# A graph network's slot placement in 300 columns instead of 500, one merged count matmul, and attribute products read from PSUM

**Profiler page.** The page is one execution under the profiler, slowest core; times in us unless marked ns, Lnnn a source line. Parts: engine busy times, 40 slices in busy tenths (PEclk is TensorE's granted clock), DMA queues, the critical chain, the costliest instruction groups (busy, mean ns, idle before and its releaser), DMA issues.

```text
span 3609.8 us, 49106 instructions
## 1 busy us (share of the span) xinstructions
PE 2936.7 (81%) x16338; PEld 2346.3 (65%) x16338; DVE 2001.4 (55%) x6739; ACT 1064.6 (29%) x1751; POOL 1556.9 (43%) x1641
## 2 busy tenths in 40 slices
PE   6778888889775898877997799887997767777647
PEld 2556555556465897677997699877997544444435
DVE  5444555444537776765773867534774645455514
ACT  2445555555333112341004400142001223222201
POOL 1444555543011663003650066202662677777760
PEclk9989999999888999999999999999997888888867
DMA  6111111111285663377767777677772122222221
GB/s 234 40 39 37 41 41 41 41 41 26 62 263 175 176 175 100 119 253 226 234 198 231 250 223 233 184 251 230 233 220 56 44 51 54 53 51 53 48 47 24
DMA packets 229114, 460.27 MB, mean 128 GB/s; under 512 B 40681, under 2 KB 95337, under 8 KB 228396
## 3 DMA queue, kind: packets, MB, share of 16 engines
q0 software_dynamic: 76992, 217.59, 22.2%
q1 hardware_dynamic: 151924, 240.14, 20.7%
HBM read 309.93 MB, written 147.65 MB: 127 GB/s over the span
## 4 chain that ended last, share of the span: by engine, by line
PE 54%; DMA 13%; POOL 12%; issue 8%; DVE 5%; another core or an unknown queue 4%; ACT 3%; SPq 0%; DVEq 0%; ACTq 0%; POOLq 0%
PE ps L731 20%; DMA chunks<-xs 12%; POOL gmsg L495 12%; PE ps L580 10%; PE ps L717 5%; PE ps L600 3%; PE ps L706 2%; PE ps L605 2%; PE ps L608 2%; ACT xs L1000 2%; PE ps L750 1%; PE ps L765 1%; PE ps L899 1%; PE ps L666 1%
## 5 line engine op out<-in xcount | busy, mean ns | idle before, releaser
L495 POOL DMA_INDIRECT rec<-chunks,idx x596 | 581.6, 976 | 961.2 <-DMA chunks<-xs 645.3
L731 PE MATMUL ps<-dhot,rec 128*128 128x168 f32 x4768 | 721.1, 312 | 63.8 <-DMA rec<-chunks,idx 24.5
L731 PEld LDWEIGHTS ps<-dhot,rec 128*128 128x128 f32 x4768 | 699.6, 193 | 84.0 <-issue 52.1
L1494 DVE TENSOR_SCALAR dhot<-iota,dcode 128x168 f32<-128x168 f32 x2384 | 568.0, 306 | 194.4 <-PE ps L731 126.0
L495 POOL DMA_INDIRECT gmsg<-gcn_rows,gcn_idx x500 | 547.0, 1094 | 266.4 <-issue 146.6
L706 PE MATMUL ps<-hrow,shot 126*128 126x128 f32 x4000 | 514.8, 290 | 180.3 <-ACT xs L1000 140.0
L706 PEld LDWEIGHTS ps<-hrow,shot 126*128 126x128 f32 x4000 | 490.3, 203 | 204.6 <-ACT xs L1000 162.3
L495 POOL DMA_INDIRECT msg<-messages,idx_buf x416 | 397.0, 954 | 471.2 <-ACT idx_buf L964 347.8
L580 PE MATMUL ps<-big,lane1h 128*128 128x500 f32 x848 | 391.4, 606 | 44.8 <-issue 44.3
L1000 ACT ACTIVATE xs<-ps 128x512 f32<-128x512 f32 x500 | 290.0, 597 | 422.4 <-DMA chunks<-xs 317.0
L1479 DVE TENSOR_SCALAR shot<-srow,lane_no 126x512 f32<-126x512 uint8 x500 | 237.9, 486 | 310.2 <-PE ps L706 246.2
(11 more groups left out here) (239 smaller groups left out, 2868.7 us busy)
## 6 DMA issues: line engine op xcount, KB each, us to landing
chunks<-xs SPq DMA_DIRECT2D x375, 256.0 KB, 4.6
tmp<-inverse_counts SPq DMA_DIRECT2D x36, 1008.0 KB
chunks<-xs SPq DMA_DIRECT2D x125, 258.0 KB, 4.4
srow<-lanes_of_slots SPq DMA_DIRECT2D x100, 320.0 KB, 4.3
messages<-big SPq DMA_DIRECT2D x25, 504.0 KB
rec<-chunks,idx POOLq DMA_INDIRECT x596
gmsg<-gcn_rows,gcn_idx POOLq DMA_INDIRECT x500
msg<-messages,idx_buf POOLq DMA_INDIRECT x416
```

The lines of the kernel that those rows point to most:

```text
L495: eng.indirect_dma_start(buf, None, table, bass.IndirectOffsetOnAxis(ap=index, axis=0)).then_inc(sem, 16)
L731: last = mm(ps[:, 4 + i % 2, (v % 3) * WT:(v % 3 + 1) * WT], rec[:, v % RS, j * P:(j + 1) * P], dhot[:, v % DS, j * WT:(j + 1) * WT], star ...
L1494: last = vec.tensor_scalar(dhot[:, v % DS, j * WT:(j + 1) * WT], iota[:, 0:WT], dcode[:, v, j:j + 1], None, ALU.is_equal)
```

**Starting point.**

| what | value |
|---|---|
| median of three executions | 3587.39 us (3586.8 to 3609.68) |
| the profiled execution: own time / span | 3611.55 us / 3609.8 us |
| busy over the span: TensorE, VectorE, ScalarE, GpSimd | 81%, 55%, 29%, 43% |
| chain that ended last, whole span | TensorE 54%, DMA 13%, GpSimd 12% |
| the same between 500 and 600 us | place (L580) 49.1%, issue 14.2%, counts (L608 and L605) 11.8% and 10.3%, message sums (L600) 10.7% |
| the same between 2900 and 2970 us | gathers of GpSimd (L495) 78.8%, issue 21.3% |

**Computes.**

```python
# 1. two rounds: per edge type a 128x128 transform of the sender, summed at the receiver, then a GRU cell
trans = jnp.einsum('nh,tdh->tnd', h, edge_W[l])
agg = jax.ops.segment_sum(trans[edge_type, src], dst, num_segments=num_nodes)
h = jax.nn.relu(_gru_cell(agg, h, ...))
# 2. three layers: mean per edge type at the receiver
msg = xw[etype, src] * norm[:, None]
h = res + jax.nn.relu(jax.nn.relu(segment_sum(msg, dst) + x @ root + bias))
# 3. one convolution summed at the sender, weighted by the sender's out-degree
msgs = deg_inv_sqrt[row] * deg_inv_sqrt[col] * x[col]
agg = jax.ops.segment_sum(msgs, row) @ W.T + b
# 4. edge attributes (16 per edge) averaged at receiver and at sender, then a two-layer MLP
out = jnp.concatenate([x, rec_attr, sent_attr], axis=1)
```

**Modification.** The slot columns are ordered by the rank's upper part first (five ranges of 512 ranks, 100 columns each) and by block second, so that an edge group touches a window of three ranges, 300 columns; the window moves twice, after 5 and 8 of 13 passes. ScalarE's two steps and the place matmul take 300 columns instead of 500. The sender-block one-hot is written a second time, beside type and attributes, into a tile of 56 columns, and one set of eight matmuls makes both counts. Slot chunks are visited in the new order. In the last network the block one-hot is written to PSUM and read from there, and one instruction makes the 400 product columns of a tile. The check that every edge has a slot is now a count.

```diff
+QCOLS = 4 * TB
+NEAR = 3 * QCOLS
+SEGMENTS = ((0, 5), (5, 8), (8, PASSES))
...
-DST_ROWS, SRC_ROWS, SB_ROWS = slice(32, 32 + TC), slice(64, 64 + A), slice(64, 64 + TB)
+DST_ROWS, SRC_ROWS, SB_ROWS = slice(96, 96 + TC), slice(32, 32 + A), slice(64, 64 + TB)
+TYPE_ROWS, COUNT_ROWS = slice(96, 96 + T), slice(64, 96 + TC)
+MC, MT = 32 + TC, 32
...
-            big = one("big", [P, 2, 4096])
+            big = one("big", [P, 2, G * NEAR])
...
-            mark = one("mark", [P, SUB, G * TC])
+            mark = one("mark", [P, SUB, G, MC])
...
+        def near_passes():
+
+            for at, (p0, p1) in enumerate(SEGMENTS):
+                ends_here = at < len(SEGMENTS) - 1
+                yield p0, p1 - ends_here, [at] * SUB
+                if ends_here:
+                    yield p1 - 1, p1, [at] * (SUB - 1) + [at + 1]
+
+        def gcn_tile(n):
+
+            r = n % (4 * QS)
+            return r // 4 * QCOLS + n // (4 * QS) * 4 + r % 4
...
-                    eng.dma_start(x1_d[i * P:(i + 1) * P, 0:cols], xs[:, i % XS, 0:cols])\
+                    at = (i % TB * QS + i // TB) * P
+                    eng.dma_start(x1_d[at:at + P, 0:cols], xs[:, i % XS, 0:cols])\
...
-                def place(slot):
+                def place(slot, at):
                     for t in range(G):
-                        last = mm(ps[:, 7, 0:NTILE], lane1h[:, slot, t, :], big[:, slot, t * NTILE:(t + 1) * NTILE],
+                        last = mm(ps[:, 7, at * QCOLS:at * QCOLS + NEAR], lane1h[:, slot, t, :],
+                                  big[:, slot, t * NEAR:(t + 1) * NEAR],
                                   start=False, stop=False, skip_group_check=True)
                     last.then_inc(q("placed"), 1)
 
+                eng.wait_ge(q("zeros"), 1)
                 eng.sem_inc(q("count_mm"), SUB)
                 eng.sem_inc(q("placed"), 1)
-                eng.wait_ge(q("zeros"), 1)
-                mm(ps[:, 7, 0:NTILE], wt("ones"), flat[:, ZERO:ZERO + NTILE], start=True, stop=False, skip_group_check=True)
-                with eng.Fori(0, PASSES) as it:
-                    for s in range(SUB):
-                        g = it * SUB + s
-                        own = sb1h[:, s % 2, :].rearrange("p (b t) -> p b t", t=G + 1)
-                        ahead = sb_seen[:, s % 2, :].rearrange("p (b t) -> p b t", t=G + 1)
-                        eng.wait_ge(q("sb_known"), g + 1)
-                        mm(ps[:, 4 + s % 2, 0:TB * G], wt("before"), own[:, :, 1:G + 1], start=True, stop=False)
-                        mm(ps[:, 4 + s % 2, 0:TB * G], wt("ones"), ahead[:, :, 0:G], start=False, stop=True)\
-                            .then_inc(q("rank_mm"), 1)
-                        eng.wait_ge(q("onehot"), g + 1)
-                        eng.wait_ge(q(f"gathered_{s}"), (it + 1) * (16 * G))
-                        for t in range(G):
-                            last = mm(ps[:, s % 2, 0:P], msg[:, s, t, :], onehot[:, s % 2, t, :], start=t == 0,
-                                      stop=t == G - 1)
-                        last.then_inc(q("summed"), 1)
-                        eng.wait_ge(q("marked"), g + 1)
-                        for t in range(G):
-                            mm(ps[DST_ROWS, 2 + s % 2, 0:P], mark[:, s, t * TC:(t + 1) * TC], onehot[:, s % 2, t, :],
-                               start=t == 0, stop=t == G - 1)
-                        for t in range(G):
-                            last = mm(ps[SB_ROWS, 2 + s % 2, 0:P], own[:, :, t + 1], onehot[:, s % 2, t, :],
-                                      start=t == 0, stop=t == G - 1)
-                        last.then_inc(q("count_mm"), 1)
-                        eng.wait_ge(q("tile_ready"), g + 1)
-                        eng.wait_ge(q("lane_ready"), g + 1)
-                        place((s + 1) % 2)
+                mm(ps[:, 7, 0:NTILE], wt("ones"), lanes_flat[:, GE:GE + NTILE], start=True, stop=False, skip_group_check=True)
+                for at, (p0, p1) in enumerate(SEGMENTS):
+                    with eng.Fori(p0, p1) as it:
+                        for s in range(SUB):
+                            g = it * SUB + s
+                            own = sb1h[:, s % 2, :].rearrange("p (b t) -> p b t", t=G + 1)
+                            ahead = sb_seen[:, s % 2, :].rearrange("p (b t) -> p b t", t=G + 1)
+                            eng.wait_ge(q("sb_known"), g + 1)
+                            mm(ps[:, 4 + s % 2, 0:TB * G], wt("before"), own[:, :, 1:G + 1], start=True, stop=False)
+                            mm(ps[:, 4 + s % 2, 0:TB * G], wt("ones"), ahead[:, :, 0:G], start=False, stop=True)\
+                                .then_inc(q("rank_mm"), 1)
+                            eng.wait_ge(q("onehot"), g + 1)
+                            eng.wait_ge(q(f"gathered_{s}"), (it + 1) * (16 * G))
+                            for t in range(G):
+                                last = mm(ps[:, s % 2, 0:P], msg[:, s, t, :], onehot[:, s % 2, t, :], start=t == 0,
+                                          stop=t == G - 1)
+                            last.then_inc(q("summed"), 1)
+                            eng.wait_ge(q("marked"), g + 1)
+                            for t in range(G):
+                                last = mm(ps[COUNT_ROWS, 2 + s % 2, 0:P], mark[:, s, t, :], onehot[:, s % 2, t, :],
+                                          start=t == 0, stop=t == G - 1)
+                            last.then_inc(q("count_mm"), 1)
+                            eng.wait_ge(q("tile_ready"), g + 1)
+                            eng.wait_ge(q("lane_ready"), g + 1)
+                            place((s + 1) % 2, at)
                 eng.wait_ge(q("tile_ready"), NG + 1)
                 eng.wait_ge(q("lane_ready"), NG + 1)
-                place((NG - 1) % 2)
+                place((NG - 1) % 2, len(SEGMENTS) - 1)
...
-                    sb_ = i // QS
-                    if i % QS == 0 and sb_ % CB == 0:
+                    sb_ = i % TB
+                    if i < TB and sb_ % CB == 0:
...
-                    c = g * GT + t
-                    b = c // (4 * QS)
+                    b = (g * GT + t) // (4 * QS)
                     last = mm(in_chunk(ps[:, b // CB, :], b // CB, b), gmsg[:, g % MSLOTS, t, :], ghot[:, g % 3, t, :],
-                              start=c % (4 * QS) == 0, stop=c % (4 * QS) == 4 * QS - 1)
+                              start=(g * GT + t) % (4 * QS) == 0, stop=(g * GT + t) % (4 * QS) == 4 * QS - 1)
...
-                with eng.Fori(0, PASSES) as it:
-                    st.enter(it, SUB)
-                    for s in range(SUB):
-                        g = it * SUB + s
-                        stage(g + AHEAD, s + AHEAD)
-                        eng.wait_ge(q("slot_known"), g + 1)
-                        eng.wait_ge(q("tile_ready"), g + 1)
-                        for t in range(G):
-                            last = act(away[:, t * NTILE:(t + 1) * NTILE], iota[:, 0:NTILE], ACT.Abs, scale=-1.0,
-                                       bias=slot_col[:, s, t:t + 1])
-                        st.do(last)
-                        eng.wait_ge(q("placed"), g + 1)
-                        act(big[:, s % 2, 0:G * NTILE], away, ACT.Relu, scale=-1.0, bias=wt("ones")[:, 0:1])\
-                            .then_inc(q("tile_ready"), 1)
-                    st.leave(PASSES)
+                for p0, p1, ats in near_passes():
+                    with eng.Fori(p0, p1) as it:
+                        st.enter(it - p0, SUB)
+                        for s in range(SUB):
+                            g = it * SUB + s
+                            stage(g + AHEAD, s + AHEAD)
+                            eng.wait_ge(q("slot_known"), g + 1)
+                            eng.wait_ge(q("tile_ready"), g + 1)
+                            for t in range(G):
+                                last = act(away[:, t * NEAR:(t + 1) * NEAR], iota[:, ats[s] * QCOLS:ats[s] * QCOLS + NEAR], ACT.Abs, scale=-1.0,
+                                           bias=slot_col[:, s, t:t + 1])
+                            st.do(last)
+                            eng.wait_ge(q("placed"), g + 1)
+                            act(big[:, s % 2, :], away, ACT.Relu, scale=-1.0, bias=wt("ones")[:, 0:1])\
+                                .then_inc(q("tile_ready"), 1)
+                        st.leave(p1 - p0)
...
-                vec.memset(flat[:, ZERO:ZERO + 4096], 0.0).then_inc(q("zeros"), 1)
+                st.did(vec.memset(mark[:], 0.0))
...
+                all_stored(eng, 0)
+                vec.memset(big[:, 1, :], 0.0).then_inc(q("zeros"), 1)
...
-                        vec.tensor_tensor(by_group(mark[:, s, :], TC)[:, :, 0:T],
+                        vec.tensor_tensor(mark[:, s, :, 0:TB], over_lanes(iota[:, 0:TB], G), over_tiles(src_sb[:, tiles], TB),
+                                          ALU.is_equal)
+                        vec.tensor_tensor(mark[:, s, :, MT:MT + T],
...
```

(72 more changed lines are left out.)

**Outcome.** The change takes **52,059.7 us** (median; 52,050.44 to 52,074.92) against 3,594.77 us before in the same comparison: 14.49 times the time, 95% interval 14.460 to 14.515. The forecast was 3,318 us.

The account below looks back on a forecast made before the run. The prediction took TensorE to pace the first loop and GpSimd's gathers the last network: 3587 - 234 (first loop) - 40 (last network) + 5 (zeroing stores) gives about 3318 us, range 3230 to 3400.

Parts of the forecast that it names:

- likeliest case: Whole kernel: faster than before, chance 0.92, at a predicted 3318 us.
- this very way to the slow side: First loop's rank windows: an edge's rank falls outside, count check starts the general path; slower given 0.06.
- The price of the general path: All layers, if the count check fails: 1300 steps a layer, an estimated 30,000 us.
- The first loop's term: First loop: smaller place and merged sender count cut the turn from 15.5 to 11 us; 52 turns save 234 us.
- a floor at 9.9 us: First loop: GpSimd comes next after TensorE, eight gathers of 953 ns plus about 0.29 us issue each.
- The forecast's 10.5 us for TensorE: First loop: TensorE's turn after place loses 3.0 us and the separate sender count 2.0 us.
- The last network's term: Last network: easing about half of the gathers' 67 us extra cost, with few waits on late sums, saves 40 us.
- the 600 estimated: Last network: one VectorE product instruction at 600 ns replaces two of 367 and 349 ns.

**Why the prediction was wrong.**

**The main cause: 76 of 53,125 edges found no slot, and that sends the whole kernel into its general path,** which redoes each layer for every pair of edge group and node block, 6,500 steps in all. The forecast's likeliest case was that every edge lies in its 300-column window; it gave a slower outcome a chance of 6 in 100. An edge's rank is the number of earlier edges from the same sender block. The smallest sender block has 101 nodes instead of 126, so its edges are fewer and its ranks grow more slowly; when the third window opens at rank 1024, this block stands at rank 948, by a count over the input. Its next 76 edges fall below the window, and the new test of filled slots sets the flag. With 76 missing edges allowed the kernel took 3,620.77 us, with 75 allowed 52,098.82 us, and with the third window opened one pass later (no edge outside) 3,625.68 us. These pin the 48,400 us on those edges.

**The step that failed was the weighing, not the search.** The forecast named this very way to the slow side and wrote the block's average rank there, 965, beside the bound, 1024. Needed was that the block's smallest rank in that group be at least 1024, so an average of 965 already says that the edges miss the window unless the draw is well above average. As an estimate, counts of random edges scatter by about the root of their mean, here 31, so 59 more than the average would have been rare. That sentence made the slow case the likely one and should have set the predicted time; it was given as a remote rival.

**The price of the general path was also too small:** about 30,000 us was estimated, which is some 4 us for each of 6,500 steps; measured are (52,059.7 - 3,625.7) / 6,500 = 7.45 us, with everything around the steps. A step is a chain without overlap. Pieces of the chain of waits after the change, in one step of 6.5 us near 5,000 us:

```profile
5000.25 0.30 DVE acc L1385
...
5000.99 0.18 DVE gen_lo L1373
...
5001.19 0.30 DVE gen_1h L1381 x2
...
5001.59 1.27 DVE gen_1h L1381 x6
5002.86 0.04 issue
5002.90 3.70 PE ps L663 x16
...
5006.74 0.30 DVE acc L1385
```

VectorE writes eight one-hots, TensorE sums, VectorE adds, and only then writes the next one-hots, since there is one buffer of each. The stage from 5,000 to 6,000 us (length, busy time and count of TensorE, its weight loads, VectorE, ScalarE and GpSimd, then granted clock, DMA share, GB/s):

```profile
5000.00:6000.00 1000.00, 521.81 (x2369) 481.23 (x2368) 312.75 (x1481) 0.00 (x0) 47.45 (x60) 0.61 0.01 3
```

TensorE, idle about half of each step, is granted 0.61 of its full clock here, a mean between its two levels (1.2 and 2.4 GHz, that is 0.5 and 1.0) and nearer to the lower: 16 records of 128 columns take 3.70 us, where the first loop's best turns take 1.78. The Trainium skill, "TensorE: Matmul & The Clock Gate", section "What's actually happening", says that the lower clock is the default and that activity releases it; the trace agrees, with 0.61 here, 0.95 in the first loop before, where TensorE was busy 87%, and 1.00 there when half of the gathers were left out and TensorE was busy without a gap.

**The first loop's term, 234 us, was worth nothing even with the window mended.** The forecast took TensorE as the pace of a 15.5 us turn and the gathers as a floor at 9.9 us, so that 5 us less matmul work would shorten the turn to 11 us. But with the third window opened one pass later the place matmuls, which end the loop, still ended at 904 us against 905. The forecast's 10.5 us for TensorE was the turn of 15.5 us less 5 us of work. By the trace before, TensorE was busy 13.5 us of that turn, so 8.5 us of work should have been left; measured are 10.6 us at a granted clock of 0.79 (0.95 before), and 8.7 us at 1.00 when half of the gathers are left out. The work shrank as forecast, but it did not set the turn. With half of the gathers left out the turns were 9.2 us with the change and 12.6 us before, 3,297.22 and 3,465.69 us in all. So the gathers hold the loop, and not by their own length of 9.9 us a turn. While GpSimd issues them back to back, the signals of finished matmuls come late: 16 of 19 such signals of the count matmuls over 1 us late, up to 14.5 us, against none of 19 in the pauses between gathers. In one turn VectorE went on 11 us after the count matmuls' recorded end. By the waits, the next indices are then staged late, and GpSimd in turn stands 225.5 us of 600 waiting for them. Most of the chain of waits before the change lay on TensorE, which hid this: the saving on TensorE became idle time on TensorE ("issue" 11% of the chain from 200 to 800 us before, 30% with the change). Attribute loads in small pieces, which the change also brings, are not the reason: loaded whole, the kernel took 3,617.92 us against 3,625.68. Why the signals come late while gathers run, whether through GpSimd's instructions or the transfers behind them, and why the two loops then end at the same time, is not shown and stays open.

**The last network's term, 40 us, was half right.** One product instruction takes 566 ns instead of two of 367 and 349, near the 600 estimated. With one source in PSUM the gathers beside it lost their whole extra, 1,110 to 953 ns, where the forecast counted on half of it. The Trainium skill, "SBUF — State Buffer", section "SBUF: two separate sides", says that VectorE with two SBUF inputs and a GpSimd operation that reads SBUF hold a shared port against one another; the trace agrees, since with a single SBUF input the gathers take 953 ns as in the first loop. No run separates the source in PSUM from the smaller number of instructions. But the time from the first to the last sum of this stretch fell only from 725 to 705 us. From 2,850 to 3,400 us the gathers made up 68.8% of the chain of waits before and 16.3% with the change, where TensorE's two sets of sums have 38%. The saving went into waits without a releaser in the profile, on VectorE ahead of the one-hots (104.4 us before, 131.7 after) and on GpSimd (30.2 and 71.4 us). They look like those of the first loop, and more than half of the signals of these sums come over 1 us late here too; that this is what took the saving is not tested.

**Where the last half per cent comes from** (3,625.68 against 3,606.69 us, with the third window opened later) is only read, not tested: the loop ends at the same time, the last network is 20 us shorter, and the four layers between end 29 us later, with ScalarE waiting 351.5 instead of 317.0 us for stores of chunks, which are now made in the new order.

**What to carry to other kernels.**

Where a change narrows a range that the data must fit, and a check guards it, the first term of the forecast is whether the smallest or largest part of the data fits; an average on the wrong side of the bound is a forecast of failure, and its price (here 48,400 us for 76 edges) outweighs every saving in the sum. An engine that fills 87% of a loop is not proved to pace it: if it is stalled from time to time by what runs beside it, less work on it can turn into longer stalls, as it did here. Leaving out half of the suspected neighbour's work in both kernels tells the two apart in two runs.

**What the runs showed of the hardware.**

- While GpSimd issued gathers back to back, the increments of the semaphores that matmuls signal stood late in the trace: of 19 count signals 16 over 1 us after the matmul's recorded end, up to 14.5 us, and none of 19 in pauses of the gathers (200 to 800 us, with the change and its third window opened one pass later). VectorE went on within 0.2 us of such an increment (537.27 to 537.41 us). With four gathers a group instead of eight, VectorE's longest wait of this kind was 2.7 us instead of 13.9.
- A VectorE product of 400 columns with one source in PSUM took 566 ns, and gathers beside it 953 ns; with two products of 208 and 192 columns, both sources in SBUF, the gathers took 1,110 ns.
- TensorE, waiting on VectorE for about half of each step of the general path, was granted 0.62 to 0.65 of its full clock in every stretch of 10,000 us from 2,000 us to the end.
